# A fused GNN and ODE kernel: x's buffer moved, a product dealt out, a buffer of its own for the last sums, row 0's factors on GpSimd

### What does this kernel compute?

```python
xn  = LN(x)
h   = mish(concat(xn[src], xn[dst], edge_attr) @ W1 + b1)
msg = mish(h @ W2 + b2)
agg = segment_sum(msg, dst)                       # 10000 x 512
u   = mish(concat(xn, agg) @ W3 + b3)
x1  = x + LN(xn + u @ W4 + b4) * gamma + beta
# the ODE starts from row 0 of LN(x1); row t of the result is its state after t steps
y0  = LN(x1)[0]
f   = lambda y: tanh(tanh(y @ F_W1.T + F_b1) @ F_W2.T + F_b2) @ F_W3.T + F_b3
out = x1 + rk4(f, y0, steps=9999, dt=1/9999)
```

### What does the change do?

1. `xraw` moves to the place of `fTh`, so x of the first two node groups is loaded behind the last first layer, ahead of (group 0) and behind (group 1) the ODE's weights; the two later loads and their waits go. Other node buffers are placed around it.
2. The last edge group's sums go to `zsum_last`, over `W2h`; their copies wait for no scatter. VectorE waits for all scatters before it first writes `Ssum`, which lies over `zsum_last`.
3. Row 0's two factors, by Ln and Exp on ScalarE and a refinement in five steps on VectorE, become an addition and a power on GpSimd, behind the last group's first scatter and ahead of its other three.
4. `row_part(2)`, a quarter of one of row 0's products, moves from behind the last combine to behind the second.
5. The wide product (four parts, L1928), made whole in the first Picard round, is dealt out, one part in each of the first four rounds, between their first and second product. `V_const` is made from it in the fourth round.

```diff
@@ buffers
+        nodes_odd = region("nodes_odd", 86016)
+        sb = sb_in(nodes_odd)
+        steps_in = sb("steps_in", [3 * H + 5, D])
+        xraw = sb("xraw", [P, 2, S, D])
...
+        last_sums = region("last_sums", 0)
+        zsum_last = sb_in(last_sums)("zsum_last", [128, S, D])
@@ SyncE
             sp.wait_ge(s["layer_up"], 2 * KD * (NE - 1) + KD)
+            for h in range(2):
+                x_load(0, 0, h)
...
+            for h in range(2):
+                x_load(1, 1, h)
...
-            sp.wait_ge(s["row_steps"], 8)
-            sp.wait_ge(s["n_lo"], 1)
-            for h in range(2):
-                x_load(0, 0, h)
...
-            sp.wait_ge(s["row_steps"], 18)
-            sp.wait_ge(s["n_lo"], 2)
-            for h in range(2):
-                x_load(1, 1, h)
@@ GpSimd
-                    zsum[0:P, q, :], None, compute_op=ALU.add,
+                    (zsum_last if last else zsum)[0:P, q, :], None, compute_op=ALU.add,
                 ).then_inc(s["scattered"], 16)
+            def row_factors():
+                pool.wait_ge(s["row_steps"], 21)
+                nc.gpsimd.tensor_scalar(row_s[:, 1, 0:1], row_mv[:, 1, 1:2], EPS, 1.0, ALU.add, ALU.mult).then_inc(s["row_steps"], 1)
+                pool.wait_ge(s["row_steps"], 22)
+                nc.gpsimd.tensor_tensor(row_s[:, 1, 1:2], row_s[:, 1, 0:1], minus_half[0:1, 0:1], ALU.pow).then_inc(s["row_steps"], 1)
+                pool.wait_ge(s["y0_stat"], 3)
+                nc.gpsimd.tensor_scalar(y0_s[:, 0:1], y0_mv[:, 1:2], EPS, 1.0, ALU.add, ALU.mult).then_inc(s["y0_guess"], 1)
+                pool.wait_ge(s["y0_guess"], 1)
+                nc.gpsimd.tensor_tensor(y0_s[:, 1:2], y0_s[:, 0:1], minus_half[0:1, 0:1], ALU.pow).then_inc(s["y0_guess"], 1)
...
                 scatter(i - 1, 0, first, last)
+                if last:
+                    row_factors()
@@ ScalarE
-                if not first:
+                if not first and at is None:
                     act.wait_ge(s["scattered"], 16 * (S * (i - 1) + q + 1))
...
-            row_guess(21, 1)
...
-            act.wait_ge(s["y0_stat"], 3)
-            nc.scalar.activation(y0_s[:, 0:1], y0_mv[:, 1:2], ACT.Ln, bias=eps_col[0:1, :]).then_inc(s["y0_guess"], 1)
-            act.wait_ge(s["y0_guess"], 1)
-            nc.scalar.activation(y0_s[:, 1:2], y0_s[:, 0:1], ACT.Exp, scale=-0.5).then_inc(s["y0_guess"], 1)
@@ VectorE
-            refine((row_s[:, 1, 2:3], row_s[:, 1, 1:2], row_s[:, 1, 3:4]), row_mv[:, 1, 1:2], "row_newton", 5)
...
-            refine((y0_s[:, 2:3], y0_s[:, 1:2], y0_s[:, 3:4]), y0_mv[:, 1:2], "y0_newton", 0)
...
                 if it == 0:
+                    parts_low()
+                if it == S - 1:
                     dve.wait_ge(s["wide_up"], 1)
                     nc.vector.tensor_tensor(four[0], banks[3][:, 64:64 + H].unsqueeze(1).to_broadcast([128, G, H]), four[3],
                                             ALU.mult).then_inc(s["V_wide"], 1)
-                    parts_low()
...
                     if st == 0:
+                        if c == 0:
+                            dve.wait_ge(s["scattered"], 16 * S * NE)
                         op = nc.vector.tensor_copy(S_c, h)
@@ TensorE
                 combine(NE - 1, q, LAST[q])
-            row_part(2)
+                if q == 1:
+                    row_part(2)
             row_part(3)
...
                 nc.tensor.matmul(banks[0][0:H, 0:NQ], V[0:KV, :], rule[:, :], start=True, stop=True).then_inc(s["q_a"], 1)
+                if isinstance(it, int):
+                    if it == 0:
+                        pe.wait_ge(s["y0_wide"], 3)
+                    op = nc.tensor.matmul(banks[3][:, 64:64 + H], y0b3_wide[:, it, :], fW1T[:, it, 0:H], start=(it == 0),
+                                          stop=(it == KD - 1))
+                    if it == KD - 1:
+                        op.then_inc(s["wide_up"], 1)
...
-                if it == 0:
-                    pe.wait_ge(s["y0_wide"], 3)
-                    for k in range(KD):
-                        op = nc.tensor.matmul(banks[3][:, 64:64 + H], y0b3_wide[:, k, :], fW1T[:, k, 0:H], start=(k == 0), stop=(k == KD - 1))
-                    op.then_inc(s["wide_up"], 1)
```

More of the change, by code:

```diff
@@ L228, in gnn_ffn_kernel @@
         nodes_weights.close()
-        nodes_high = region("nodes_high", 69632)
-        sb = sb_in(nodes_high)
[L231 to L237, removed]
+        nodes_lhs = region("nodes_lhs", 65536)
+        sb = sb_in(nodes_lhs)
+        steps_lhs = sb("steps_lhs", [3 * H + 5, 2, S, P + 1], f32r)
+        nodes_lhs.close()
+        xTh, xTl = [], []
+        nodes_even = region("nodes_even", 69632)
+        sb = sb_in(nodes_even)
+        xTh.append(sb("xTh0", [128, KD, R], f32r))
+        xTl.append(sb("xTl0", [128, KD, R], f32r))
+        nodes_even.close()
+        nodes_odd = region("nodes_odd", 86016)
+        sb = sb_in(nodes_odd)
+        steps_in = sb("steps_in", [3 * H + 5, D])
+        xraw = sb("xraw", [P, 2, S, D])
+        xTh.append(sb("xTh1", [128, KD, R], f32r))
+        xTl.append(sb("xTl1", [128, KD, R], f32r))
+        nodes_odd.close()
+        nodes_high = region("nodes_high", 124096)
+        sb = sb_in(nodes_high)
         steps_rhs = sb("steps_rhs", [3 * H + 5, D], f32r)
@@ L256, in gnn_ffn_kernel @@
         stages_low.close()
-        row_early = region("row_early", 104064)
+        last_sums = region("last_sums", 0)
+        zsum_last = sb_in(last_sums)("zsum_last", [128, S, D])
+        last_sums.close()
+        row_early = region("row_early", 104448)
         sb = sb_in(row_early)
@@ L303, in gnn_ffn_kernel @@
             "p_in steps_hi steps_lo rhs_hi rhs_lo "
-            "o_set  o_mat_up o_mats o_slope_up o_slope y0_stat y0_guess y0_newton y0_made y0T_up y0T "
+            "o_set  o_mat_up o_mats o_slope_up o_slope y0_stat y0_guess  y0_made y0T_up y0T "
             "y0_row a_up a_made V_made q_a q_g q_w q_h q_v ag_up ag_out  st_z st_zs st_g st_x st_h st_acc "
@@ L522, in _, with x_load @@
                 sp.dma_start(node_staging[:, n, :, :], node_pieces[n][0]).then_inc(s[("n_staged", "n_staged1")[n]], 16)
+            def x_load(j, b, h):
+                w = slice(2 * h, 2 * h + 2)
+                sp.dma_start(xraw[0:SPLIT, b, w], x_rows[j, 0:SPLIT, w]).then_inc(s[X_IN[b][h]], 16)
+                sp.dma_start(xraw[SPLIT:P, b, w], x_rows[j, SPLIT:P, w]).then_inc(s[X_IN[b][h]], 16)
             sp.wait_ge(s["layer_up"], 2 * KD * (NE - 1) + KD)
+            for h in range(2):
+                x_load(0, 0, h)
             for g in range(G):
@@ L860, in sums_out @@
                 act.wait_ge(s["c_up"], S * i + q + 1)
-                if not first:
+                if not first and at is None:
                     act.wait_ge(s["scattered"], 16 * (S * (i - 1) + q + 1))
                 bank = banks[4 + q % 2 if at is None else at]
-                nc.scalar.activation(zsum[0:P + 1, q, :], bank[0:P + 1, :], ACT.Copy).then_inc(s["c_out"], 1)
+                nc.scalar.activation((zsum if at is None else zsum_last)[0:P + 1, q, :], bank[0:P + 1, :], ACT.Copy).then_inc(s["c_out"], 1)
             def exp(n, m, bias=None, first=False):
@@ L1326, in sum_rows_out, with row0_add @@
                 nc.vector.tensor_tensor(sum_row_i[:, :], sum_row[:, :], dcol_f[:, :], ALU.add).then_inc(s["sumrow_made"], 1)
-            def row0_add(i, q, first=False):
+            def row0_add(i, q, first=False, of=zsum):
                 if first:
@@ L1334, in row0_add @@
                     wait_apart(dve, s["row0_sum"], S * i + q)
-                nc.vector.tensor_tensor(b3_bc[96:P + 1, :], b3_bc[96:P + 1, :], zsum[96:P + 1, q, :], ALU.add).then_inc(s["row0_sum"], 1)
+                nc.vector.tensor_tensor(b3_bc[96:P + 1, :], b3_bc[96:P + 1, :], of[96:P + 1, q, :], ALU.add).then_inc(s["row0_sum"], 1)
             def z_low(i, q, at=None):
@@ L1423, in _ @@
                 z_low(NE - 1, q, LAST[q])
-                row0_add(NE - 1, q - 2)
+                row0_add(NE - 1, q - 2, of=zsum_last)
             for q in range(S - 2, S):
-                row0_add(NE - 1, q)
+                row0_add(NE - 1, q, of=zsum_last)
             row_wait(8)
@@ L1921, in picard @@
                 nc.tensor.matmul(banks[2][0:NQ, 0:H], hq[:, 0:NQ], M_T[:, :], start=True, stop=True).then_inc(s["q_v"], 1)
-            for it in range(S):
+            for it in range(KD):
                 picard(it)
-                if it == 0:
-                    pe.wait_ge(s["y0_wide"], 3)
-                    for k in range(KD):
-                        op = nc.tensor.matmul(banks[3][:, 64:64 + H], y0b3_wide[:, k, :], fW1T[:, k, 0:H], start=(k == 0), stop=(k == KD - 1))
-                    op.then_inc(s["wide_up"], 1)
-            with pe.Fori(S, PICARD) as it:
+            with pe.Fori(KD, PICARD) as it:
                 picard(it)
```

### What does the profiler show before the change?

The page is one execution under the profiler, slowest core; times in us unless marked ns, Lnnn a source line. Parts: engine busy times, 40 slices in busy tenths (PEclk is TensorE's granted clock), DMA queues, the critical chain, the costliest instruction groups (busy, mean ns, idle before and its releaser), DMA issues.

```text
span 1223.4 us, 18890 instructions
## 1 busy us (share of the span) xinstructions
PE 1135.5 (93%) x5343; PEld 912.1 (75%) x5343; DVE 823.9 (67%) x1646; ACT 852.6 (70%) x1376; POOL 617.9 (51%) x737
## 2 busy tenths in 40 slices
PE   0869999999999999999669899999999999999996
PEld 0758888888888888877424688888888888888884
DVE  3547767677675776556538677777777777777767
ACT  2567778577685877655338687887878888778772
POOL 5430523415234141202100467877877878778776
PEclk9979999999999999999669999999999999999999
DMA  8798423324243341141630455566676556566424
GB/s 227 242 335 309 94 50 77 82 53 93 39 87 70 64 92 25 26 118 26 132 79 1 135 139 142 142 170 162 169 181 162 141 156 175 158 179 178 124 77 139
DMA packets 86283, 154.42 MB, mean 126 GB/s; under 512 B 45592, under 2 KB 48862, under 8 KB 78605
## 3 DMA queue, kind: packets, MB, share of 16 engines
q1 hardware_dynamic: 51676, 122.96, 36.4%
q0 software_dynamic: 34560, 30.90, 12.5%
HBM read 100.68 MB, written 52.97 MB: 126 GB/s over the span
## 4 chain that ended last, share of the span: by engine, by line
PE 87%; DVE 5%; ACT 3%; issue 2%; POOL 2%; DMA 2%; SPq 0%; DVEq 0%; POOLq 0%; ACTq 0%
PE bank L1725 34%; PE bank L1767 18%; PE bank L2007 18%; PE bank L1729 6%; PE bank L2003 3%; PE bank L2059 1%; PE bank L1958 1%; PE bank L1949 1%; POOL rows L705 1%; DMA rows<-in_x_dram,dst_cur 1%; PE bank L1793 1%; DMA xraw<-in_x_dram 1%; PE bank L1854 1%; PE bank L1794 1%; DVE e_stats L1175 1%
## 5 line engine op out<-in xcount | busy, mean ns | idle before, releaser
L715 POOL DMA_INDIRECT message_sums<-zsum,sum_row_i x36 | 74.0, 2055 | 202.6 <-DMA message_sums<-zsum,sum_row_i 150.7
L1767 PE MATMUL bank<-fTh,W1h 128*128 128x500 f32 x360 | 139.7, 388 | 1.6 <-DVE fTl L1200 1.6
L1725 PE MATMUL bank<-W4h,uTh 128*125 128x512 f32 x320 | 132.2, 413 | 0.0
L2007 PE MATMUL bank<-xTh,W3ah 128*128 128x500 f32 x320 | 131.3, 410 | 0.0
L808 POOL TENSOR_TENSOR xnb<-xraw,b_bc 125x512 f32<-125x512 f32 x80 | 103.9, 1298 | 51.8 <-DVE Pex L1562 51.8
L1725 PE MATMUL bank<-W4h,uTl 128*125 128x512 f32 x320 | 126.3, 395 | 0.0
L1725 PE MATMUL bank<-W4l,uTh 128*125 128x512 f32 x320 | 126.1, 394 | 0.0
L2007 PE MATMUL bank<-xTh,W3al 128*128 128x500 f32 x320 | 125.8, 393 | 0.0
L2007 PE MATMUL bank<-xTl,W3ah 128*128 128x500 f32 x320 | 125.1, 391 | 0.0
L1767 PE MATMUL bank<-fTh,W1l 128*128 128x500 f32 x320 | 124.7, 390 | 0.0
L1767 PE MATMUL bank<-fTl,W1h 128*128 128x500 f32 x320 | 124.4, 389 | 0.0
(11 more groups left out here) (292 smaller groups left out, 3206.6 us busy)
## 6 DMA issues: line engine op xcount, KB each, us to landing
message_sums<-b_bc SPq DMA_DIRECT2D x20, 1024.0 KB, 10.6
xraw<-in_x_dram SPq DMA_DIRECT2D x40, 448.0 KB
agg<-message_sums SPq DMA_DIRECT2D x20, 896.0 KB
ob<-in_x_dram SPq DMA_DIRECT2D x20, 896.0 KB
out_dram<-ob SPq DMA_DIRECT2D x19, 896.0 KB
steps_in<-sums_by_time SPq DMA_DIRECT2D x60, 62.5 KB
attr<-in_edge_attr_dram SPq DMA_DIRECT2D x20, 125.0 KB
drow_i<-in_dst_dram SPq DMA_DIRECT2D x10, 244.1 KB
```

Of the source, the lines that this page charges most:

```text
L715: nc.gpsimd.indirect_dma_start(message_sums[:, :], bass.IndirectOffsetOnAxis(ap=(sum_row_last if last else sum_row_i)[:, q:q + 1], axis=0) ...
L1725: op = nc.tensor.matmul(to, l, r, start=(m == 0), stop=(m == len(passes) - 1))
L1767: op = nc.tensor.matmul(banks[m][:, 0:R], l, r, start=(n == 0), stop=(n == len(passes) - 1))
L2007: op = nc.tensor.matmul(banks[m][:, 0:R], l, r, start=False, stop=(n == len(passes) - 1))
```

### How fast was the old version?

| | |
|---|---|
| time, median of 3 runs | 1223.69 us (1222.73 to 1224.21) |
| profiled execution, its own time | 1225.09 us |
| its span | 1223.4 us |
| busy: TensorE, VectorE, ScalarE, GpSimd | 1135.5, 823.9, 852.6, 617.9 us |
| granted TensorE clock, slices 20 and 21 (581 to 642 us) | 0.6 of full; 0.9 or more around them |
| TensorE idle between the second and the third of the last combines | 1.02 us, from 574.08 |
| last copy of sums (L865) starts; ScalarE idle before it, for a scatter | 578.66; 2.19 us |
| first scatter of the last group starts on GpSimd | 579.47 us |
| VectorE: end of row 0's variance to use of its factor | 596.56 to 597.95 us, again 600.83 to 602.28 |
| ScalarE: `x` normed (L1014) | 597.03 to 599.95 us |
| Picard rounds, TensorE's first product of each (L1916) | 607.93, 611.41, 613.99, 616.00, 618.10 us, then every 2.2 |
| loads of the first `agg` issued, all scatters landed | 624.55 us |
| TensorE: guess at all times (L1939), Runge-Kutta stages (L1958) start | 630.41, 637.75 us |

### Faster or slower?

About level: a run takes 0.31% less time than it did.

| | before | changed |
|---|---|---|
| time, median, 8 runs each | 1224.24 us | 1220.42 us (1218.21 to 1222.47) |
| ratio | | 0.9969 (95%: 0.9958 to 0.9979) |
| a second set of runs: 31 and 10 | 1224.48 us | 1219.61 us, ratio 0.9966 (0.9951 to 0.9980) |
| profiled execution, its own time; span | 1225.09; 1223.4 us | 1222.47; 1220.7 us |

So the change made the kernel 0.31% faster, 3.8 us. The forecast's likeliest case was 7.0 us (1223.7 to 1216.7); the time lies inside the range, 0.08 us under its upper end.

A forecast was written before the change was run, and what follows sets the result against it. No engine is full from about 571 to 640 us; row 0's chain holds up the long TensorE stretch. Terms of 1.7, 3.9, 0.7 and 1.0 sum to 7.3 us, less 0.3: 1216.7 us, range 1213.5 to 1220.5.

The forecast's parts named there:

- row 0's chain: Row 0's small pieces on TensorE, VectorE and ScalarE between last edge and first node group, about 571 to 640 us.
- x's load off row 0's path: Row 0's sum, ready at 591.04, taken up by VectorE at 594.97; x loaded early was to save 3.9 us.
- The product's part in TensorE's hole: One of row 0's two late product parts moves into TensorE's 1.02 us idle between second and third combine: about 1.7 us.
- The factors by power on GpSimd: Row 0's factors, 1.39 us each, were to take about 1.05 on GpSimd with hand-overs: 0.7 us for both.
- The wide product dealt out: The wide product's 1.92 us holds up the second Picard round; dealt out in four pieces it was to save 1.0 us.
- The low parts on VectorE: In the second Picard round, claimed to be the limit once the wide product is dealt out; within that 1.0 us term.
- GpSimd holding three scatters back: Strongest contrary case: last scatters land near 642.5, delaying the stages' sum from 631.5; about 1227.5 us; slower had chance 0.05.
- that the placement costs nothing: Moving the node stage's buffers to new places: the prediction has no term and no cost for it.
- The four terms: Savings on row 0's way to the node stage: 1.7, 3.9, 0.7 and 1.0 us, together 7.3 us.
- hand-overs: New hand-overs brought by the change: 0.3 us taken off the terms' sum.
- what leaves row 0's chain comes off the time nearly in full: No engine is full there and its end starts the long TensorE stretch, so savings should reach the total time nearly whole.

### Why was the prediction right in its mechanism and too high in its size?

The kernel became 3.8 us faster (ratio 0.9969) where 7.0 had been forecast. The gain came from row 0's chain, most of it by loading x early; the new places of the buffers, for which the forecast had no term, cost 2.6 us of it. That 1220.42 us still lies in the forecast's range, 0.08 us under its end, is luck: the range allowed for no such cost.

**The main cause of the gain: x's load off row 0's path.** It was forecast that VectorE, held by x's load, would take up row 0's product 3.9 us sooner once x was there early. In the trace that step brought 4.15 us (the changed kernel's lead went from 1.19 to 5.34): VectorE took up the product 0.04 us after its end instead of 3.93, and the product itself was 0.26 us shorter. With the loads alone put back late, the changed kernel took 1223.53 us instead of 1219.61: 3.9 us. This step was right, in mechanism and size.

**The product's part in TensorE's hole, with the last sums in a buffer of their own.** One of the two parts that stood behind the last combine went where TensorE idled. Forecast 1.7 us; the lead went from -0.49 to 1.19, 1.68 us. The last copy of sums no longer waited for a scatter (2.19 us before). That this was needed showed in a kernel with the early loads and the shared buffer: the wait grew to 3.91 us and 1.1 us of the gain was lost.

**The factors by power on GpSimd.** Forecast 0.7 us for both. The way from the use of the product to that of the first factor fell from 2.98 to 2.57 us, from there to y0 from 4.33 to 3.90: 0.84 us.

**The wide product dealt out.** Forecast 1.0 us; the lead grew by 0.94 over the nine rounds. Each of the four parts left about 0.14 us in its round, as had been estimated, and the second round started 1.5 us sooner. The low parts on VectorE do limit the second round, as had been said, but they did so before: its last product and the third round's start are 1.12 us apart in both kernels.

**GpSimd holding three scatters back.** This was the way in which the change might have lost: the last three scatters wait on GpSimd for row 0's factors, then come 15.35 us apart, land near 642.5 us and hold up the write of the stages' sum, which had been put near 631.5. The three started at 596.27, 606.17 and 615.90 us, so 9.8 us apart, and had landed by 625.42, when the loads behind them were issued. VectorE first wrote over the sums' buffer at 635.84. No wait came of it. The 15.35 us of the first scatter before the change had stood beside the loads of x and of the ODE's table. With x loaded early and the rest as before the same scatter had its successor after 10.33 us, so it was no measure of one alone. The price was too high as well: the sum is first written at 641.97 us before the change and at 635.84 after it, so that scatters landed at 642.5 would have held it 6.7 us, and not 11.

**The step that failed: that the placement costs nothing.** The four terms came to 7.3 us and were to reach the end less 0.3 for hand-overs. The terms measured 7.6 together, but only 3.8 us reached the end. The forecast has no term for the moves of buffers that make room for the early load of x, so it put them at nothing. They cost 2.6 us. With the buffers at their new places and nothing else, the kernel before took 1227.08 us instead of 1224.48, ratio 1.0021. Every node tile took 6.640 us instead of 6.606 with TensorE never idle, 2.7 us over 80 tiles. One start address does it: the transposed (turned) x of the odd node groups, `xTh1` and `xTl1`, at byte 104448 of the kernel's SBUF regions instead of 104064. With that buffer 384 bytes higher (one small buffer, which alone left the tile at 6.606 us, moved out of its way, and row 0's early buffers moved along) the kernel before has the slower tile in full. With it at 106112 or 104832 in the changed kernel, and those early buffers still moved, the tile is 6.606 again. The changed kernel with 106112 took 1218.43 us, ratio 0.9951, 6.0 us faster than before.

Why that address slows TensorE is open. The products with W4, whose operands are where they were, slowed too (395 to 397 ns in the mean for one of them), so it isn't only TensorE's own reading of the moved buffer. A third of the loss stands at three of them in a row, once in every eight tiles, while ScalarE copies into the turned x: 0.79 us in each of the six traces with the slow tile, 0.70 in each of the four with the fast one. That points at a write into that buffer beside TensorE's reads, but no run took the write away, and the other two thirds lie elsewhere. The Trainium skill ("SBUF — State Buffer", section "SBUF: two separate sides") says that on the engine side only the port pair shared by GpSimd and VectorE makes anyone wait, and that TensorE never waits. That leaves no room for an effect like this if it is one of contention; the runs show a pace that hangs on a start address, and the measurement decides.

**The rest: TensorE's clock.** The second step that didn't hold is that what leaves row 0's chain comes off the time nearly in full. In the first trace 2.2 us of the lead were gone by the deviation product, as TensorE spent longer at 1.2 GHz instead of 2.4 in two stretches. The guess at all times took 8.33 us to the stages, with a granted clock of 0.63, where the kernel before had taken 7.34 at 0.72; the way from the offsets of the ODE's sums to the deviation took 6.61 at 0.55 instead of 5.42 at 0.69. In a second trace of the same program these were 6.85 at 0.77 and 5.41 at 0.68, and the kernel was 4.4 us faster. The times of that set follow the granted clock: three executions with a mean of 0.974 took 1217.05 to 1218.08 us, four with 0.969 took 1220.89 to 1222.35. So a large part of this is a spread between executions of one program.

It may not be all. The two stretches took 14.9 to 15.0 us together in three of the four traces that have every piece of the change (one of the changed kernel, two with another start of the turned x) and 12.3 in the fourth, against 12.4 to 13.2 in the six others. And without the placement's cost the changed kernel gained 6.0 us, not 7.6. Against that, the mean granted clock over the changed kernel's second set was no lower than in the kernel before (0.971 and 0.970). Whether the change brings the longer stretches on more often stays open.

The pieces' 7.6 us less 2.7 for the placement are 4.9 us. The medians moved by 3.8 us in one set of runs and by 4.9 in another, and the 1.1 us between the two sets is within the spread of single times (the changed kernel's 8 span 4.3 us).

By ratios the account is: placement +0.21%, early loads on top of it -0.18%, the other pieces on top of it -0.28%, and 0.06 to 0.09% more for both together, which is less than the intervals, some 0.1% to each side: -0.31 to -0.34%, as measured.

### What carries over to other kernels?

- Price a move of buffers by itself: run the old program with the new addresses. A start 384 bytes off cost a TensorE-bound stage 0.5%, 2.6 us, where the same change with another start won 6.0.
- Compare the lead at the same steps all the way down two traces, also where TensorE is at 100% in both. Here a lead that shrank evenly was a slower pace (2.2 us over 67 tiles), and one that dropped at once was the clock (1.0 and 1.2 us). Compare the clock over the same work and not over the same times, as one kernel is ahead.
- An early load can delay other transfers that something waits for. With the last sums in the shared buffer, 1.1 us of the 3.5 that the load of x won went into a longer wait for a scatter; with a buffer of their own nothing waited.

### What did the runs show of the hardware that was not expected?

- A TensorE-bound node tile takes 6.606 or 6.640 us by the start address of one operand buffer, the same to 0.001 us in four traces with the first pace and in six with the second. With the slow start, groups take 26.61 and 26.51 us in turn, with others 26.43 each.
- The same program took 3.65 us less over three stretches in one execution than in another, as TensorE's granted clock was higher there (0.72, 0.77 and 0.68 against 0.50, 0.63 and 0.55), and its time was 4.4 us less.
- Scatters of 125 rows of 2 KB, each behind the one before, came every 9.6 to 9.9 us when little else ran. Beside the loads of x and of the ODE's table the next one came after 15.35 us in one trace and after 19.59 in another (the placement alone); with x loaded early, after 10.33.
